# Expert tiles of a routed feed-forward: one table read per tile instead of two or three, and when TensorE's sequencer does it

### What is the reference?

```python
def _moe(x, gate, w1, w2, w3):
    xf = x.reshape(-1, D)
    probs = jax.nn.softmax(xf @ gate, axis=-1)
    w, idx = jax.lax.top_k(probs, TOP_K)
    w = w / jnp.sum(w, axis=-1, keepdims=True)
    oh = jax.nn.one_hot(idx, N_EXPERTS, dtype=xf.dtype)
    comb = jnp.einsum('nk,nke->ne', w, oh)
    out = jnp.zeros_like(xf)
    for e in range(N_EXPERTS):
        h = jax.nn.silu(xf @ w1[e]) * (xf @ w3[e])
        out = out + comb[:, e:e + 1] * (h @ w2[e])
    return out.reshape(B, S, D)
...
xn = _layernorm(x, axis=-1)
x = x + _L0_attn_ref(xn, ...) + _L0_ffn_ref(xn, ...)
```

### Which lines change?

The second weights lie in buffers of 512 columns per expert (two blocks of 256), as the first ones do, so that one offset serves both and the table `eoff2` is gone; six loads of 256 KB per expert take the place of twelve of 128 KB. The table reads of tile i+1 are issued after the second matmul of the first products of tile i's second step, ahead of the tile. The four addresses of the second weights that `pe_down` needs in a step are lowered (`nc.tensor.lower_ap`) between the last matmuls of that step's first products.

```diff
-WLOADS = 16 * 2 * (KT * NC + NM)
+WLOADS = 16 * 2 * (KT * NC + NC)
...
-            nc.vector.tensor_scalar(eoff2, ef, float(D), None, ALU.mult)
...
-        W2 = [[sb(f"W2_{h}{m}", [P, NE * D], F32R) for m in range(NM)] for h in range(2)]
+        W2 = [[sb(f"W2_{h}{c}", [P, NE * CW], F32R) for c in range(NC)] for h in range(2)]
...
-                for m in range(NM):
-                    at = W2_AT + (h * NM + m) * D
-                    sp.dma_start(W2[h][m][:, e * D:(e + 1) * D].bitcast(F32), w_d[e, :, at:at + D]).then_inc(w_in, 16)
+                for c in range(NC):
+                    at = W2_AT + (h * NC + c) * CW
+                    sp.dma_start(W2[h][c][:, e * CW:(e + 1) * CW].bitcast(F32), w_d[e, :, at:at + CW]).then_inc(w_in, 16)
...
-        def pe_hidden(pe, s, off):
+        def down_weights(s, off, m, h, use):
+            return use(W2[h][s % NC][:, m * D:][:, bass.DynSlice(off, D)])
+
+        def pe_hidden(pe, s, off, plan_next, down):
...
                     last = nc.tensor.matmul(ps[:, HB + s % 3, :], l, r, start=(n == 0), stop=(n == 5))
                     n += 1
+                    if c == 1 and n == 2:
+                        plan_next(i + 1)
+                    if n in (2, 3, 4, 5) and down is not None:
+                        down_weights(down[0], down[1], (n - 2) // 2, (n - 2) % 2, nc.tensor.lower_ap)
...
-                wh, wl = (W2[h][2 * c + m][:, bass.DynSlice(off, D)] for h in range(2))
+                wh, wl = (W2[h][c][:, m * D:][:, bass.DynSlice(off, D)] for h in range(2))
...
-            off, off2 = {}, {}
+            off, loads = {}, {}
+
+            def plan_tile(i):
+
+                if i < TILES:
+                    off[i] = pe.value_load(eoff[0:1, i:i + 1], min_val=0, max_val=(NE - 1) * CW)
+                    if i < ALL_BY:
+                        loads[i] = pe.value_load(need[0:1, i:i + 1], min_val=WLOADS, max_val=NE * WLOADS)
+
+            plan_tile(0)
             pe_x(pe, 0)
...
-                    if c == 0:
-                        off[i] = pe.value_load(eoff[0:1, i:i + 1], min_val=0, max_val=(NE - 1) * CW)
-                        off2[i] = pe.value_load(eoff2[0:1, i:i + 1], min_val=0, max_val=(NE - 1) * D)
-                        if i < ALL_BY:
-                            pe.wait_ge(w_in, pe.value_load(need[0:1, i:i + 1], min_val=WLOADS, max_val=NE * WLOADS))
-                        elif i == ALL_BY:
-                            pe.wait_ge(w_in, NE * WLOADS)
-                    pe_hidden(pe, s, off[i])
+                    if c == 0 and i <= ALL_BY:
+                        pe.wait_ge(w_in, loads[i] if i < ALL_BY else NE * WLOADS)
+                    pe_hidden(pe, s, off[i], plan_tile, (s - 2, off[(s - 2) // NC]) if s >= 2 else None)
...
-                    pe_down(pe, s - 2, off2[(s - 2) // NC])
+                    pe_down(pe, s - 2, off[(s - 2) // NC])
```

More of the change, by code:

```diff
@@ L767, in linear_attention @@
         iota = pblk[:]
-        idx, wts, eoff, eoff2, need = plan
+        idx, wts, eoff, need = plan
         xn_flat = xn[:].rearrange("p j d -> p (j d)")
@@ L2013, in build @@
         plan = [qs[:, 0, i * 72:i * 72 + TILES].bitcast(dt) for i, dt in
-                enumerate((mybir.dt.uint32, F32, mybir.dt.int32, mybir.dt.int32, mybir.dt.int32))]
+                enumerate((mybir.dt.uint32, F32, mybir.dt.int32, mybir.dt.int32))]
         pblk_zero, ahead_loaded, y2_stored, z_stored, r1_stored, xf_stored, wh_stored, wl_stored = (
```

### What did one profiled run look like?

How to read it: one execution, slowest core, us unless ns; L and a number is a source line. 1 busy time by engine, 2 the same in 40 slices (tenths; PEclk the granted TensorE clock), 3 DMA queues, 4 the chain that set the end, 5 groups by cost and what they waited for, 6 DMA issues and landing times. The chain is left out here.

```text
span 1757.8 us, 28850 instructions
## 1 busy us (share of the span) xinstructions
PE 1575.0 (90%) x10024; PEld 1301.8 (74%) x10024; DVE 884.0 (50%) x1891; ACT 594.2 (34%) x1220; POOL 498.6 (28%) x375
## 2 busy tenths in 40 slices
PE   2589999989999689999999999955799999999998
PEld 1477877867876567877877888845677888888886
DVE  6576666566563356456455455474233333333332
ACT  0024544434455323333333231210233333333333
POOL 5323212202200133343342341211133333333332
PEclk9689999999999989999999999977899999999999
DMA  2554245225230324344343332103942222222221
GB/s 67 103 104 90 56 75 116 58 60 115 52 66 14 123 89 125 107 139 114 99 147 102 92 104 54 14 11 85 295 130 37 34 34 37 37 37 37 37 37 25
DMA packets 99698, 138.87 MB, mean 79 GB/s; under 512 B 11264, under 2 KB 68352, under 8 KB 99568
## 3 DMA queue, kind: packets, MB, share of 16 engines
q1 hardware_dynamic: 80176, 106.89, 22.9%
q0 software_dynamic: 19392, 30.16, 9.7%
HBM read 79.18 MB, written 57.28 MB: 78 GB/s over the span
## 5 line engine op out<-in xcount | busy, mean ns | idle before, releaser
L1861 PE MATMUL ps<-W,xT 128*128 x1206 | 324.0, 404 | 21.2 <-DMA W<-w_scratch 13.3
L533 DVE TENSOR_REDUCE negm<-ps 128x1 f32<-128x512 f32 (+3 forms) x384 | 220.3, 597 | 111.7 <-PE ps L361 110.1
L455 ACT ACTIVATE prob<-ps 128x512 f32<-128x512 f32 x320 | 189.3, 600 | 225.8 <-PE ps L388 222.8
L1861 PEld LDWEIGHTS ps<-W,xT 128*128 128x128 f32 x1206 | 212.7, 189 | 69.1 <-issue 34.4
L1949 DVE TENSOR_TENSOR h<-sl,ps 128x256 f32<-128x256 f32 x201 | 84.6, 421 | 312.7 <-ACT sl L1919 312.7
L1839 POOL DMA_INDIRECT out<-yo,qs x67 | 106.2, 1586 | 336.1 <-ACT yo L1931 336.1
L358 PE MATMUL ps<-kp,qs 128*128 128x512 f32 (+3 forms) x512 | 166.1, 370 | 26.3 <-DMA kp<-qk_scratch 15.6
L1919 ACT ACTIVATE sl<-ps 128x256 f32<-128x256 f32 x201 | 77.0, 383 | 278.6 <-PE ps L1861 278.6
L358 PEld LDWEIGHTS ps<-kp,qs 128*128 128x128 f32 x512 | 93.4, 198 | 84.1 <-issue 48.6
L382 PE MATMUL ps<-qs,kp 128*128 128x512 f32 (+3 forms) x512 | 137.5, 331 | 1.5 <-DMA qs<-negT 1.5
L78 PE MATMUL ps<-W,hT 128*128 x402 | 129.7, 323 | 0.0
(11 more groups left out here) (261 smaller groups left out, 3576.5 us busy)
## 6 DMA issues: line engine op xcount, KB each, us to landing
qk_scratch<-qk SPq DMA_DIRECT2D x24, 512.0 KB, 2.8
qs<-qk_scratch SPq DMA_DIRECT2D x96, 128.0 KB
W<-w_scratch SPq DMA_DIRECT2D x48, 256.0 KB, 5.0
rt<-in_L_ffn_w SPq DMA_DIRECT2D x24, 384.0 KB, 4.4
w_scratch<-whi SPq DMA_DIRECT2D x24, 384.0 KB, 2.6
w_scratch<-wlo SPq DMA_DIRECT2D x24, 384.0 KB, 2.8
kp<-qk_scratch SPq DMA_DIRECT2D x96, 64.0 KB
W<-w_scratch SPq DMA_DIRECT2D x48, 128.0 KB, 5.1
```

The source lines that it names most:

```text
L455: nc.scalar.activation(o, w, ACT.Exp, scale=HD ** -0.5).then_inc(exp_done, 1)
L533: nc.vector.tensor_reduce(dst, src, AX, ALU.max, negate=True).then_inc(max_evac, 1)
L1861: last = nc.tensor.matmul(ps[:, HB + s % 3, :], l, r, start=(n == 0), stop=(n == 5))
```

### What were the times without the change?

| what | value |
|---|---|
| time, median of 3 (lowest to highest) | 1759.88 us (1757.55 to 1761.71) |
| profiled execution: its time, its span | 1759.59 us, 1757.8 us |
| TensorE busy, of the span | 1575.0 us (90%) |
| TensorE busy in 1400 to 1500 us of the span | 99.54 us, 592 matmuls, granted clock 1.00 |
| TensorE busy in 1200 to 1240 us | 15.79 us, granted clock 0.71 |
| weights into SBUF | 48 loads of 256 KB and 48 of 128 KB |
| TensorE idle before the first products, all tiles | 21.2 us, of which 13.3 us until a weight load |

### What did the forecast say?

The prediction took TensorE to set the time in the expert tiles, with a hole at each tile's start from its sequencer's table reads. It summed 1760 - 13 (holes) - 2 (weight loads) = 1745 us, between 1737 and 1757 us.

### Did it help?

Run time went down by 1.7%.

The kernel takes 1731.72 us after the change (median of 4, 1728.01 to 1732.83) against 1760.8 us before on the same chip: ratio 0.9829, 95% interval 0.9811 to 0.9846, so 29 us faster. The profiled execution has a span of 1731.1 us, 26.7 us less than the span before. The forecast was 1745 us, 1737 to 1757.

The account below looks back on a forecast made before the run.

Parts of the forecast that it names:

- one returning hole: Each expert tile's start: TensorE idles while its sequencer stands at table reads; closes in nearly all 67 tiles if the queue covers the read.
- one late hole: Tile starts: 0.30 and 0.17 us, about 0.24 us a tile; over 67 tiles 16 us at most, 13 us taken.
- a confirmation: Weight loads ahead of first products: 14.7 us idle ending in "issue", over some 50.6 tiles, so 0.29 us a tile.
- The discount: Tile starts: 13 us taken of 16, since some holes are short and a smaller one may open in the second step.
- the term of 2 us: First tile's wait for 24 weight loads: six fewer issues at 0.49 us are 3 us, 2 counted, as transfers may limit.
- The early lowering of addresses: Second products: their weights' addresses show no stall of their own, so lowering them earlier brings nothing by itself.
- The way to the other side: Second step: 0.3 us hole from the read, addresses worked out twice, 0.05 us in 201 steps; about 1767 us; slower, 0.08.

### Why was the prediction right about the cause and wrong about the size?

**The main cause.** The change takes away the holes (idle time of TensorE) at tile starts, where its sequencer stood at its table reads. Before, a tile took 8.09 us in the first tiles, which made three reads at their start, and 7.45 us in the later ones, which made two; after, every tile takes 7.17 us. That is 14 x 0.92 + 50 x 0.285 = 27.2 us, and the profiled span is 26.7 us shorter. The runs show that it is the reads: with one read fewer per tile, still at the start and nothing issued ahead, the tiles with one read left had no hole, those with two took 7.48 us, and the kernel went from 1762.0 to 1736.2 us; the unchanged two or three reads moved into the tile ahead took it to 1739.4 us. Either part closes the late tiles' holes, so the two gains don't add up.

**Right.** The stretch was read as bound by TensorE, with one returning hole, that at a tile's start, caused by the reads. The hole was expected to close in nearly all tiles, and it did.

**The term that was mis-sized.** The prediction took one late hole, 0.24 us, for all 67 tiles, 16 us at most, and counted 13; the holes were worth 27.2 us. Two things were left out:
- The first tiles read a third value, the count of weight loads to wait for, which the diff shows under `if i < ALL_BY`. Their start came 0.95 us on average after the last second product, where 0.12 us is the step without a hole, and such a tile cost 0.92 us from start to start, 12.9 us over 14 tiles. Of the 0.92 us the third read is 0.64 (8.09 - 7.45), 8.9 us over 14 tiles. Both starts that the prediction measured lie near 1600 us, among the later tiles. What it took for a confirmation, 0.29 us a tile of the weight loads' idle time from 1320 to 1700 us, mixed both kinds: 4.4 us at 5 early starts and 10.3 us at 45 late ones.
- The first six products behind a hole also ran longer, 1.65 us instead of 1.55. So a late hole, 0.19 us on average, cost 0.285 us. The rows read beforehand showed 1.65 against 1.54 and it was not counted; it is some 6 us over 64 tiles. The two holes read, 0.30 and 0.17 us, averaged more than the late holes do, which gave back 3 us.

The wait against a register's value that comes with the third read is not the cost: first tiles with two reads, one of them that count, took 7.48 us, and late tiles with two reads and no such wait 7.45.

**The discount that was not due.** 3 us were taken off because a smaller hole might open where the read goes. None did: the second step's first products took 1.62 us before and after. The sequencer's lead covers two reads there, and the changed kernel makes one in late tiles and two in early ones.

**The weight loads: the term of 2 us was nothing.** Six fewer issues did bring the last one 2.45 us nearer to the first, but then the last transfer took 7.59 us instead of 5.10, and from the first issue to the last landing it was 17.05 us as against 17.01. In the other kernels it was 17.8 us with 24 loads and 16.9 to 17.5 with 18, so no 2 us show anywhere. The bytes are the same, and the DMA engines were 93% busy before and 90% after from 1230 to 1248 us, which fits a stretch that the transfers limit; no run tests that.

**The early lowering of addresses.** The prediction held that it brings nothing by itself. In the changed kernel that is so: without it the kernel took 1731.1 us, with it 1731.7. But it does build lead: with the reads at the start, two per tile in the first 16, it took the kernel from 1736.2 to 1731.6 us, and those tiles from 7.48 to 7.18 us. The rows that the prediction went by show no stall at the second products, and rightly: their address instructions only make the sequencer later at the reads.

**The way to the other side** (a read in the second step stalling as long as two did, and addresses worked out twice, about 1767 us) did not come about: tiles take 7.17 us with and without the early lowering, and from 1400 to 1700 us of the kernel after the sequencer has four address instructions a step at the line of the lowering (500 in 125 steps) and none at the second products, which had four a step before. Nothing is worked out twice. By its own terms it came to more: 67 x 0.06 us for the larger hole, 201 x 0.05 and the 2 us off for the loads make 1772 us.

### What carries over to other kernels?

In these kernels TensorE's sequencer had a lead, and a table read into a register was free up to that lead and cost its full time beyond: make the reads fewer, or put them where the lead is longer, and don't add up the gains of both. Size such a hole by the distance from tile to tile, start to start, and in each kind of tile that the code distinguishes; the busy share (99.5% here) hides it, and the releaser that the profile names need not be the cause.

### What did the runs show of the hardware?

The instructions of the first table read of a tile in the kernel before, on TensorE's sequencer (count, lowest, median and highest ns, first and last start):

```profile
L1891 PEldq TENSOR_LOAD <-qs x50: 296/302/310, 1325.0 to 1693.5; - x50
L1891 PEldq FUSED_REGOPS  x50: 151/151/151, 1325.4 to 1693.9; - x50
L1891 PEldq SEQ_ASSERT  x50: 18/18/18, 1325.6 to 1694.1; - x50
```

- A read is these three instructions. With the gaps between them a single read at the start takes 0.61 us on average (one read per tile at the start, late tiles) and two take 1.30 us (the kernel before, late tiles). The tiles say the same: three reads against two, 8.09 - 7.45 = 0.64 us.
- The lead can be read where no hole opens, as the time from the first read to the product that it could delay: 1.34 us at a tile's start, and 1.81 us there with the addresses lowered early. In the second step, behind its first two products, it is 1.66 us. At the start 0.26 us of it go to a wait and an address behind the reads, in the second step 0.06 us, so the reads have about 1.1 and 1.6 us (an estimate, by differences). One read at the start and two in the second step (1.23 us) are then covered, as measured; two at the start exceed it by about the 0.19 us of the late hole, and three (1.90 us) by about the 0.83 us of the early one.

Where that lead begins, ahead of the late tile that starts at 1605.44 us in the kernel before. VectorE writes the low part of `hT`, which the second products need (start us, us):

```profile
1602.85 0.42 DVE L1953 TENSOR_TENSOR hT<-ps,hT 128x256 fp32r<-128x256 f32 x1
```

And the first address instruction of the second products on TensorE's sequencer (ns, start us):

```profile
L78 PEldq FUSED_REGOPS  x1: 42/42/42, 1603.3 to 1603.3; - x1
```

- The lead at a tile's start begins with this write. In all 67 tiles of the kernel before, this address instruction starts 0.04 us after VectorE has written, and the first read 0.50 us after it, at most 0.66. With the addresses lowered early the second products have no such instruction, and a read at the start comes 0.07 us after the write. That is 0.43 us sooner, nearly all of the 0.47 us that the lead gained. So what bounded the lead here is VectorE's result, for which the sequencer waits ahead of the reads, and the lowering took four address instructions out from between.
- The Trainium skill gives TensorE's queue 64 entries (TensorE: Matmul & The Clock Gate, section "Architectural detail: the array is 16× 32×32, not 1× 128×128"). No run here shows the depth. At 0.12 us per second product, of a weight load and a matmul, a lead of 1.1 us is an estimated 18 entries, so by that page too it was not the queue's size that limited the lead.
- Behind a hole the first weight load starts with the first product (both at 1605.44 us in the kernel before), where it starts 0.12 us ahead of it without a hole (1605.17 and 1605.29 after the change). The six products then take 0.1 us longer.
